# Two stacked recurrences on eight cores: the opening rearranged, seeds moved to another engine, part of the sweep's end moved ahead

## The edit

x comes in other parts, all four issued from ScalarE's queue: steps 5 and 6 first, then 7, then 0 and 1, then 2 to 4. The products of steps 0 with 1 and of 2 with 3 are made as one group with twice the columns. The idle tile that TensorE multiplies while it waits is cleared by VectorE and has 384 columns, where it was cleared by GpSimd and had 512. In the early steps ScalarE makes no signal copies and no squares; each early state has a tile of its own, and the squares follow later. The seeds of the second layer's sums are ScalarE copies between the gates and the tanh, and the square of a state now follows the first layer's seed. TensorE takes the first layer's product before that of z. At a sweep's end `partly` and `sloped` are computed one step earlier, and the leaked state of a sweep's first step by its own instruction ahead of the gates.

```diff
-            sp.dma_start(x_part(x_sb, 3, 5), x_part(x, 3, 5)).then_inc(x_loaded[0], DMA_INC)
-            sp.dma_start(x_part(x_sb, 5, 8), x_part(x, 5, 8)).then_inc(x_loaded[2], DMA_INC)
...
-            pool.memset(idle[:, :], 0.0).then_inc(idle_ready, 1)
...
-            def multiply_x(k):
...
-                        last = product(x_product(k)[:, o, :], x_cols[:, place(k), c, :], wx_sb, c, o, start=o == c == 0)
+                        last = product(x_product(k, steps)[:, :, o, :], x_cols[:, place(k):place(k) + steps, c, :], wx_sb, c, o, start=o == c == 0)
...
             def full_step(u, fed, multiplied, states, multiply=product):
                 recur1(u, states, multiply)
+                pe.wait_ge(h0_fed, fed)
+                recur0(u + LAG, None, multiply)
                 pe.wait_ge(z_ready, multiplied)
                 multiply_z(u + 1, False, multiply)
-                pe.wait_ge(h0_fed, fed)
-                recur0(u + LAG, None, multiply)
...
-                nc.tensor.matmul(bank, idle[:, 0:P], idle[:, :], start=True, stop=True, skip_group_check=True)
+                nc.tensor.matmul(bank[:, 0:FILL], idle[:, 0:P], idle[:, :], start=True, stop=True, skip_group_check=True)
...
             multiply_x(5)
-            pe.wait_ge(x_loaded[6], DMA_INC)
             multiply_x(6)
+            pe.wait_ge(x_loaded[7], DMA_INC)
             multiply_x(7)
             pe.wait_ge(wh_loaded, DMA_INC)
             pe.wait_ge(xw_ready, 1)
             recur0(-2, 0)
             pe.wait_ge(x_loaded[0], DMA_INC)
-            multiply_x(0)
+            multiply_x(0, 2)
             pe.wait_ge(xw_ready, 2)
             recur0(-1, NC)
-            multiply_x(1)
             pe.wait_ge(x_loaded[2], DMA_INC)
-            multiply_x(2)
+            multiply_x(2, 2)
             for t in range(BEGUN):
                 pe.wait_ge(h0_fed, t + 1)
                 recur0(t)
                 if t == 0:
                     pe.wait_ge(w1z_loaded, DMA_INC)
                 elif t == 1:
-                    multiply_x(4)
+                    pe.wait_ge(xw_ready, 6)
                 pe.wait_ge(z_ready, t + 1)
                 multiply_z(t - 1, alone=True)
                 if t == 0:
-                    multiply_x(3)
+                    multiply_x(4)
             pe.wait_ge(h0_fed, BEGUN + 1)
             recur0(BEGUN)
...
-            act.dma_start(x_part(x_sb, 0, 1), x_part(x, 0, 1)).then_inc(x_loaded[5], DMA_INC)
-            act.dma_start(x_part(x_sb, 1, 3), x_part(x, 1, 3)).then_inc(x_loaded[6], DMA_INC)
...
+            def seed1(u):
+                nc.scalar.activation(acc1[u % 2][:, :, 0:CHUNKS], bias1[:, :, :], ACT.Copy)
+
+            act.dma_start(x_part(x_sb, 0, 2), x_part(x, 0, 2)).then_inc(x_loaded[5], DMA_INC)
+            act.dma_start(x_part(x_sb, 2, 3), x_part(x, 2, 3)).then_inc(x_loaded[7], DMA_INC)
+            act.dma_start(x_part(x_sb, 3, 5), x_part(x, 3, 5)).then_inc(x_loaded[0], DMA_INC)
+            act.dma_start(x_part(x_sb, 5, 8), x_part(x, 5, 8)).then_inc(x_loaded[2], DMA_INC)
...
                 seed0(t + 1)
                 step0(t, NC * (t + AHEAD)).then_inc(h0_fed, 1)
-                nc.scalar.activation(signals[:, t + 2:t + 3], ones[:, :], ACT.Copy).then_inc(h0_known, 1)
...
                     u = t - 2
-                    if u >= 1:
-                        act.wait_ge(squared, u)
...
-                            tanh = nc.scalar.activation(h1[1][:, c, 1:CHUNKS], mixed[:, c, 0:CHUNKS - 1], ACT.Tanh)
+                            tanh = nc.scalar.activation(early1[0][:, c, 1:CHUNKS], mixed[:, c, 0:CHUNKS - 1], ACT.Tanh)
                         else:
-                            tanh = nc.scalar.activation(h1[u % 2][:, c, :], mixed[:, c, 0:CHUNKS], ACT.Tanh)
+                            tanh = nc.scalar.activation(state1(u)[:, c, :], mixed[:, c, 0:CHUNKS], ACT.Tanh)
                         tanh.then_inc(h1_ready if u == FULL - 1 else h1_known, 1)
-                    if u >= 0:
-                        square(u - 1)
                 if t <= FULL:
                     for c in range(NC):
                         act.wait_ge(summed_z, NC * t + c + 1)
                         open_gate(t - 1, c, biased=True)
+                if t >= FULL:
+                    square(t - FULL - 1)
+                if t == FULL:
+                    act.wait_ge(bias1_spread, 1)
+                    act.wait_ge(gate_ready, gates(FULL - 1))
+                    seed1(FULL + 1)
...
             step0(BEGUN, NC * (BEGUN + AHEAD)).then_inc(h0_known, 1)
             seed0(BEGUN + 1).then_inc(h0_fed, 1)
+            act.wait_ge(h1_ready, states1(FULL - 1))
+            square(FULL - 1)
...
                     open_gate(u, c, biased=u == FULL)
-                if u < LAST:
-                    square(u - 1)
-                else:
+                if u < FULL + 2:
+                    square(u - FULL + 1)
+                if u >= LAST:
                     nc.scalar.activation(out_cols[:, j, :, :], z[u % 2][:, :, :], ACT.Copy).then_inc(z_kept, 1)
-                if u == FULL:
-                    act.wait_ge(squared, FULL)
+                if u < STEPS1 - 1:
+                    act.wait_ge(gate_ready, gates(u))
+                    seed1(u + 2)
                 for c in range(NC):
                     act.wait_ge(mixed_ready, gates(u - 1) + c + 1)
                     nc.scalar.activation(state1(u)[:, c, :], mixed[:, c, 0:CHUNKS], ACT.Tanh).then_inc(h1_last if j == STEPS - 1 else h1_ready, 1)
                 step0(u + LAG, NC * (u + LAG + AHEAD)).then_inc(h0_known, 1)
                 seed0(u + LAG + 1).then_inc(h0_fed, 1)
+                if u < LAST - 1:
+                    if j == STEPS - 1:
+                        act.wait_ge(h1_last, NC * (u // STEPS + 1))
+                    else:
+                        act.wait_ge(h1_ready, states1(u))
+                    square(u)
...
+            def slope_starts(u):
+
+                done = (u // STEPS) * SLOPE_STEPS
+                dve.wait_ge(slope_steps, done + 1)
+                nc.vector.tensor_tensor(partly[:, :, 1:CHUNKS], slopes[:, :, 1:CHUNKS], starts1(u)[:, :, 0:CHUNKS - 1], ALU.mult).then_inc(slope_steps, 1)
+
+            def finish_slope_starts(u):
+                dve.wait_ge(squared, u - FULL + 1)
+                dve.wait_ge(slope_steps, (u // STEPS) * SLOPE_STEPS + 2)
                 nc.vector.scalar_tensor_tensor(sloped[:, :, 1:CHUNKS], square_place(u - 1)[:, :, 0:CHUNKS - 1], 1.0, partly[:, :, 1:CHUNKS], ALU.subtract, ALU.mult)\
                     .then_inc(slope_steps, 1)
-                add_slope(u)
-                dve.wait_ge(slope_steps, done + 2)
+
+            def next_starts1(u):
+                done = (u // STEPS) * SLOPE_STEPS
+                add_slope(u).then_inc(slope_steps, 1)
+                dve.wait_ge(slope_steps, done + 3)
                 for c in range(NC):
                     dve.wait_ge(h1_last, (u // STEPS) * NC + c + 1)
                     nc.vector.tensor_tensor(moves[:, c, 1:CHUNKS], ends1[:, c, 0:CHUNKS - 1], sloped[:, c, 1:CHUNKS], ALU.subtract).then_inc(slope_steps, 1)
                 for c in range(NC):
-                    dve.wait_ge(slope_steps, done + 3 + c)
+                    dve.wait_ge(slope_steps, done + 5 + c)
...
+            nc.vector.memset(idle[:, :], 0.0).then_inc(idle_ready, 1)
...
-            add_bias0(6, 2)
-            add_bias0(7, 3)
...
-            add_bias0(0, 4)
+            add_bias0(6, 1, 2)
+            add_bias0(7, 1, 3)
             dve.wait_ge(half0_ready, NC)
-            add_bias0(5, 1)
-            add_bias0(1, 5)
-            add_bias0(2, 6)
-            add_z(-1, 1)
-            add_bias0(3, 7)
-            add_bias0(4, 8)
-            add_z(0, 2)
+            add_bias0(5, 1, 1)
+            add_bias0(0, 2, 4)
+            add_bias0(2, 2, 5)
+            dve.wait_ge(h0_fed, 1)
+            add_z(-1)
+            nc.vector.tensor_copy(bias1[:, :, :], bias1_cols.unsqueeze(2).broadcast_to([P, NC, CHUNKS])).then_inc(bias1_spread, 1)
+            dve.wait_ge(h0_fed, 2)
+            add_z(0)
+            add_bias0(4, 1, 6)
...
+                if FULL <= u < LAST and j < STEPS - 1:
+                    slope = add_slope(u)
+                    if j == STEPS - 2:
+                        slope.then_inc(slope_steps, 1)
+                        slope_starts(u + 1)
+                if u < LAST and j == STEPS - 1:
                     next_starts1(u)
                 if u >= FULL - 1 and u < STEPS1 - 1:
-                    seed1(u + 2)
-                    if FULL <= u < 2 * FULL - 1:
-                        dve.wait_ge(early_slopes, u - FULL + 2)
-                        slope = add_slope(u)
-                        if j == STEPS - 2:
-                            slope.then_inc(slope_steps, 1)
-                    if u < LAST and j == STEPS - 2:
-                        dve.wait_ge(slope_steps, (u // STEPS) * (NC + 2) + 1)
```

(118 more changed lines are left out.)

13 lines of the change are left out of this document (4 added, 9 removed).

## What the kernel has to compute

```python
def _L0_cond_ref(x, h0, Wx, Wh, b):              # x (4, 512, 256), h0 (4, 256)
    xw = jnp.einsum('ntd,dh->nth', x, Wx) + b
    def step(prev_h, xw_t):
        next_h = jnp.tanh(xw_t + prev_h @ Wh)
        return (next_h, next_h)
    ...
def _L1_cond_ref(h_t, z, W, b, alpha):           # W (256, 512)
    ...
    leak = 1.0 - alpha
    def step(h, z_t):
        gate = jax.nn.sigmoid(h @ Wh.T + z_t @ Wz.T + b)
        h_new = jnp.tanh(h * leak + gate * z_t)
        return (h_new, h_new)
    ...
x = x + _L0_cond_ref(x, cond_1024, L0_cond_Wx, L0_cond_Wh, L0_cond_b)
x = x + _L1_cond_ref(cond_1024, x, L1_cond_W, L1_cond_b, L1_cond_alpha)
```

## Baseline

| what | us |
|---|---|
| time, median of 3 runs (90.3 to 91.28) | 91.19 |
| the profiled execution's own time | 91.14 |
| its span, slowest core (cores 86.3 to 89.4) | 89.4 |
| PE busy (2108 matmuls) | 78.4, 88% of the span |
| DVE busy (368 instructions) | 66.7, 75% |
| ACT busy (312 instructions) | 58.3, 65% |
| chain that ended last: PE, DVE, ACT, DMA | 41%, 25%, 20%, 6% |

### One profiled run, no edit

One profiled execution on the slowest core, in us unless ns is written; L12 is line 12 of the kernel. 1 busy time (PEld: TensorE's weight loads), 2 busy tenths in 40 slices (PEclk: granted clock), 3 DMA queues, 4 the chain that ended last, 5 costly groups with the idle time before them and its releaser, 6 DMA issues.

```text
span 89.4 us, 4988 instructions; the slowest of 8 cores (86.3 to 89.4 us)
## 1 busy us (share of the span) xinstructions
PE 78.4 (88%) x2108; PEld 69.3 (78%) x2108; DVE 66.7 (75%) x368; ACT 58.3 (65%) x312; POOL 0.8 (1%) x6
## 2 busy tenths in 40 slices
PE   4969997988898799999799999889999979999951
PEld 1249986967797789988689898679989869899850
DVE  0001434787899898898989878989889988879991
ACT  2420274999877478787577776757777756877860
POOL 3000000000000000000000000000000000000000
PEclk9999999999999999999999999999999999999999
DMA  0887000000000000000000000000000000011012
GB/s 9 231 211 254 7 0 7 0 0 11 4 7 0 0 7 0 7 7 0 0 11 0 11 0 7 0 7 0 7 0 7 0 4 7 0 66 62 7 59 59
DMA packets 1894, 2.41 MB, mean 27 GB/s; under 512 B 208, under 2 KB 1360, under 8 KB 1872
## 3 DMA queue, kind: packets, MB, share of 16 engines
q1 hardware_dynamic: 1584, 1.90, 7.2%
q10 hardware_dynamic: 288, 0.20, 0.9%
HBM read 1.58 MB, written 0.52 MB: 24 GB/s over the span
## 4 chain that ended last, share of the span: by engine, by line
PE 41%; DVE 25%; ACT 20%; DMA 6%; issue 5%; ACTq 1%
PE acc L198 40%; DVE gated L446 12%; ACT gate L344 7%; DMA x_sb<-x_dram 6%; ACT h L405 5%; DVE mixed L451 5%; ACT h L323 2%; ACT ends L405 2%; DVE moves L485 2%; ACT acc L317 1%; ACT gate L342 1%; ACT h L382 1%; PE mixed L198 1%; DVE h L488 1%; ACT early_squares L352 1%
## 5 line engine op out<-in xcount | busy, mean ns | idle before, releaser
L198 PE MATMUL acc<-h,wh_sb 128*64 128x64 f32 x720 | 29.6, 226 | 0.8 <-ACT h L323 0.6
L198 PE MATMUL acc<-z,w1z_sb 128*64 128x64 f32 x672 | 27.6, 224 | 0.9 <-DVE z L442 0.9
L198 PE MATMUL acc<-h,w1h_sb 128*64 128x64 f32 x576 | 24.7, 228 | 4.1 <-DVE h L488 2.3
L198 PEld LDWEIGHTS acc<-h,wh_sb 128*64 128x64 f32 x720 | 25.6, 141 | 1.4 <-ACT h L323 1.2
L198 PEld LDWEIGHTS acc<-h,w1h_sb 128*64 128x64 f32 x576 | 19.7, 137 | 8.4 <-ACT h L405 5.4
L198 PEld LDWEIGHTS acc<-z,w1z_sb 128*64 128x64 f32 x672 | 23.1, 137 | 2.3 <-DVE z L442 1.2
L446 DVE TENSOR_TENSOR gated<-gate,z 128x64 f32<-128x64 f32 x80 | 14.8, 222 | 8.0 <-ACT gate L344 5.4
L405 ACT ACTIVATE h<-mixed 128x64 f32<-128x64 f32 x62 | 11.3, 224 | 8.2 <-DVE mixed L451 6.9
L344 ACT ACTIVATE gate<-acc 128x64 f32<-128x64 f32 x70 | 11.9, 222 | 7.0 <-PE acc L198 5.9
L317 ACT ACTIVATE acc<-xw 128x128 f32<-128x128 f32 x44 | 12.3, 279 | 1.8 <-PE acc L198 1.8
L323 ACT ACTIVATE h<-acc 128x128 f32<-128x128 f32 x43 | 12.0, 278 | 1.0 <-PE acc L198 0.2
(11 more groups left out here) (53 smaller groups left out, 40.0 us busy)
## 6 DMA issues: line engine op xcount, KB each, us to landing
out_dram<-out_cols SPq DMA_DIRECT2D x3, 128.0 KB, 1.8
wx_sb<-wx_dram SPq DMA_DIRECT2D x1, 256.0 KB, 3.5
wh_sb<-wh_dram SPq DMA_DIRECT2D x1, 256.0 KB, 5.4
w1z_sb<-w1z_dram SPq DMA_DIRECT2D x1, 256.0 KB, 5.9
w1h_sb<-w1h_dram SPq DMA_DIRECT2D x1, 256.0 KB, 6.1
x_sb<-x_dram SPq DMA_DIRECT2D x1, 192.0 KB, 5.6
x_sb<-x_dram ACTq DMA_DIRECT2D x1, 128.0 KB, 5.6
x_sb<-x_dram SPq DMA_DIRECT2D x1, 128.0 KB, 5.4
```

The lines of the kernel that those rows point to most:

```text
L198: last = nc.tensor.matmul(out[TILE * j:TILE * (j + 1)], w[:, c, o * P + TILE * j:o * P + TILE * (j + 1)], rows, start=start, stop=False, s ...
```

## On the chip

The kernel now needs 1.3% less time.

The changed kernel takes 90.57 us (median of 20 runs, 89.32 to 91.62) against 91.32 us before (20 runs, 90.15 to 92.95). The ratio is 0.9873 (95% interval 0.9835 to 0.991): faster by about 1.2 us. The ratio compares only those executions that lie within 1.5% of their own kernel's fastest; ten of the twenty of the changed kernel and seven of the twenty before lie higher, which is why the two medians are only 0.75 us apart.

What follows compares the result with a forecast made beforehand. No engine was taken as full: a loop from gate over gating, mixing and tanh to the second layer's products sets the pace. Gains 0.8 + 0.4 + 0.3 + 1.0 - 0.3 = 2.2 us gave 89.0 us, range 87.4 to 91.2.

Steps and rivals of the forecast that it cites:

- the early squares: Early steps: the square stands in the chain for 0.20 us between tanh and gate; four leave it, gaining 0.8 us.
- The ordinary steps keep their length: About 36 full steps: seed and square only fill ScalarE's gaps of 0.26 and 0.19 us, so the length stays.
- The way to the other side: Full steps: seed and square don't fit the gaps; 0.1 us more each, 92.6 us; slower by over 1%: chance 0.12.
- the put-off squares: Squares put off from the opening burden two full steps, costing 0.3 us.
- z no longer waits behind a bias addition: Opening: TensorE waits 0.58 us for z, made after a bias addition that now comes later; counted gain 0.4 us.
- TensorE starts the first products sooner: Opening: x's new, larger first part lets TensorE start the same products sooner and without a break; estimated gain 0.3 us.
- The sweeps' ends: Four sweep ends: correction gone ahead, moves start 0.2 us sooner; with 0.05 us for the leaked state, 1.0 us together.
- The leaked state made ahead: At each of four sweep ends, making the leaked state ahead should give 0.05 us more.

## Afterwards

### Why the kernel became faster, and why by half of what was forecast

**Main cause.** The gain is in the opening: the second layer's second z (the input of its second step) no longer stands behind a group of products with x and two bias additions. That brings the first gating from 4.22 us to 3.12 us after the first layer's step 0, 1.1 us on every core. With the products and additions back in the old order the kernel took 91.21 us, 1.002 of the kernel before: the whole gain was gone.

**Two more terms of the opening, of opposite sign.** The time is that of the slowest of eight cores, and the cores differ by when x arrives. The new parts of x let the cores start closer together: the middle core is later, the slowest sooner. With the old parts alone the kernel took 91.13 us, 0.9992 of the kernel before. The shortened idle product took about as much away: with 512 columns alone the changed kernel took 89.23 us, 0.973 instead of 0.9873. With both of these as before, and all else as changed, it took 0.9847 of the kernel before, 1.4 us less: the gain needs neither of them. It comes from the order of the products, 1.1 us, and from the steps after the opening, which add 0.4 us by the traces. By ratios: undoing the order costs 1.5%, undoing the parts 1.2% (and 1.2% again with the long idle product), undoing the short idle product brings 1.4% (and 1.5% again with the old parts). Order 1.1 us and steps 0.4 us by the traces, parts 1.1 us less 1.3 us for the idle product by the ratios: 1.3 us, against 1.2 us measured.

The prediction was 89.0 us, 2.2 us faster, with 87.4 to 91.2 us as its range. The direction was right and the time lies in the range; the size was about twice the measured one. It came out too large because the 0.8 us of the early squares came to nothing (0.02 us) and the 1.3 us that the shorter idle product costs were not in the sum. That it was no further off is luck in part, for errors of the other sign met these: the order of the products was worth 0.7 us more than counted, the new parts of x 0.8 us more. Step by step:

- *The ordinary steps keep their length, since the seed fits the gap before the tanh and the square the gap before the gates.* Right: 1.69 us before and after. The way to the other side, 0.1 us more in each of 36 steps, did not come.
- *Four squares leave the early chain: 0.8 us.* This is the step that failed most. The first three intervals between gatings did fall, from 1.55, 1.52 and 1.53 us to 1.34, 1.33 and 1.32 us, 0.6 us together. The fourth grew from 2.05 to 2.64 us and gave it all back: the four together went from 6.65 to 6.63 us. ScalarE has there a square and a seed before the first layer's seed and tanh, and one more square before the next gates, and all of them are on the chain. I had counted the put-off squares as 0.3 us in two full steps behind; those steps did not grow. With one seed and three squares moved to other places the interval was 2.08 us, and the kernel took 0.9815 of the kernel before.
- *z no longer waits behind a bias addition: 0.4 us.* The mechanism was right, and the term too small: 1.1 us. I had looked at the wait of 0.58 us alone; the group of products ahead of it, which pairing moved out of the way, counted as well.
- *TensorE starts the first products sooner: 0.3 us.* The sign was a matter of which core. The first products began at 4.17 to 5.30 us over the cores, where they had begun at 4.58 to 4.84 us, and the part with steps 0 and 1 lands later: TensorE waits for it until 9.13 us on the core that waits longest. With the parts as before, the slowest core's step 0 began at 12.8 us instead of 11.8 us in the profiled execution, and by the ratios the new parts are worth 1.1 us. I reckoned with one core's trace, where the spread of the cores decides.
- *The idle product* had no term in the sum at all. The change's own cut from 512 to 384 columns cost 0.7 us by the executions compared (89.95 to 89.23 us, medians of those in the ratios) and 1.3 us by the ratios, since the kernel before took 91.27 us beside the one and 91.65 us beside the other.
- *The sweeps' ends: 1.0 us in four.* Mis-sized: 0.15 us each, 0.6 us together. The correction did leave the place ahead of the moves, yet they started only 0.08 us sooner. They also need the last tanh, which had begun 0.33 us before; the slope's product still ahead of them began 0.32 us before, and had held them up for 0.20 us in the kernel before. So the wait for the tanh is the likelier limit, though the chain of waits goes through the slope's product and no run separates the two. The leaked state made ahead gave 0.07 us, near the 0.05 us forecast. The step ahead of the first end grew by 0.13 us, and the remaining steps by some thousandths each, which leaves 0.4 us.

What stays open is how the longer idle product helps with the old parts of x: cores at a low clock remained in that run (1.7 in each execution compared, against 1.5), and only the number of slow cores in the profiled execution fell, from four to two. That the short one costs time in the changed kernel is shown. That the clock is the means is argued, not shown, since no run changed the clock alone. For it speaks that five of the changed kernel's ten executions compared have a core with a low mean clock, which is then the slowest, and took 90.01 to 90.41 us, while with the long idle product no execution has one. Against it as the whole cause speaks that the other five, without such a core, took 89.32 to 89.89 us, all but one of them more than the 89.15 to 89.44 us with the long product.

### What to carry to other kernels

When the metric is the slowest of several cores, read a change of the opening on all cores: a transfer that makes the middle core later can still make the kernel faster. Work that is put off does not vanish: look for the next place on the same engine where it meets the chain, here one step later. And a product that only keeps TensorE busy while data come is part of the kernel's timing, to be tried at its old length before it is shortened.

### What the runs showed of the hardware

With the parts of x put back as before, TensorE idled 2.37 us on core 6; from 8 to 10 us its granted clock then read 0.50, which is 1.2 of 2.4 GHz, with 0.63 and 0.66 in the microsecond before and after. A group of 16 matmuls took 0.85 us from start to start there, and 0.47 us from 11.17 to 11.64 us, where the clock read 1.00. The granted clock does not show every slow stretch: in the kernel before, core 6 was fully busy from 8 to 9 us with 24 matmuls at a shown clock of 1.00, about as many as at 0.50 (44 in two microseconds), where later microseconds have 36 to 42. The Trainium skill, "TensorE: Matmul & The Clock Gate", section "Seeing it yourself", warns that the clock's trace events are not to be trusted one by one; this trace agrees, since groups of 16 matmuls followed each other in 0.85 us under both readings.

The total bytes of the load did not change, only the queue that issued two parts of x, and the 128 KB part landed 4.7 to 5.8 us after its issue instead of 6.7 to 7.4 us. The Trainium skill, "DMA: Bandwidth & Descriptors", section "Issuing engines are not separate DMA queues", says that transfers of all issuing engines run on the same 16 DMA engines. The runs agree: the first of the second layer's weights landed later by about half a microsecond (8.8 to 9.6 us from the span's start instead of 8.2 to 8.8 us, issue and time to landing added), and the last transfer of all at 9.4 to 10.3 us, where it was 9.6 to 10.2 us. What the queue changed is the order of landing.
